# A small addition on GpSimd in place of a bare semaphore increment before each group of gathers

### What does this kernel compute?

```python
h = relu(layernorm(x))
edge_in = concat([h[row], h[col], dist], axis=1)
e = silu(edge_in @ eW1 + eb1)
e = silu(e @ eW2 + eb2)
agg = segment_sum(e, row, num_segments=12500)
out = silu(concat([h, agg], axis=1) @ nW1 + nb1) @ nW2 + nb2
return x + out
```

### What does the change do?

In front of a group's first gather GpSimd's bare increment of `gt` goes. In its place stands a wait until `gt` has the count of the groups before, and an addition of one 128x1 tile to itself, into a new tile `tick` that nothing reads; the addition increments `gt` when it is done. The two waits in front, and the four gathers, stay.

```diff
@@ -148,6 +148,7 @@
         dsum = sb("dsum", [P, CHB], fp32)
+        tick = sb("tick", [P, 1], fp32)
         SI = ga([P, NS], fp32)
@@ -381,7 +382,8 @@
                     if u == 0:
                         ge(e, s["z1"], g - 3)
                         e.wait_ge(s_rec[k], i * 16 + 16)
-                        e.sem_inc(s["gt"], 1)
+                        ge(e, s["gt"], g)
+                        e.tensor_tensor(tick[:, :], pidx[:, :], pidx[:, :], ALU.add).then_inc(s["gt"], 1)
                     e.indirect_dma_start(G[k * U + u], None, q_d,
                                          bass.IndirectOffsetOnAxis(ap=RB[k][:, u, 1:2], axis=0))\
                      .then_inc(s_g[k * U + u], 16)
```

### Where does the old version spend its time?

The page is one execution under the profiler, slowest core; times in us unless marked ns, Lnnn a source line. Parts: engine busy times, 40 slices in busy tenths (PEclk is TensorE's granted clock), DMA queues, the critical chain, the costliest instruction groups (busy, mean ns, idle before and its releaser), DMA issues.

```text
span 3750.2 us, 87058 instructions
## 1 busy us (share of the span) xinstructions
PE 3073.5 (82%) x23941; PEld 2579.9 (69%) x24184; DVE 2358.7 (63%) x7760; ACT 1866.4 (50%) x4061; POOL 2701.5 (72%) x2778
## 2 busy tenths in 40 slices
PE   5688898898886888888888888888888888887678
PEld 4377776677765777777777777777777777776554
DVE  8687778777774566666666666666666666665441
ACT  0376767777775444444444444444444444444321
POOL 0188888888888777777777777777777777777530
PEclk9687878887886999999999999999999999999889
DMA  2000000000000222222222222222222222224992
GB/s 79 3 15 22 17 15 22 17 15 22 17 12 13 55 53 54 53 54 53 54 53 54 53 54 53 54 53 54 53 54 53 54 54 53 54 54 49 38 74 57
DMA packets 379597, 161.57 MB, mean 43 GB/s; under 512 B 324822, under 2 KB 347670, under 8 KB 379478
## 3 DMA queue, kind: packets, MB, share of 16 engines
q0 software_dynamic: 75008, 126.93, 17.5%
q1 hardware_dynamic: 304310, 32.32, 7.0%
q10 hardware_dynamic: 160, 0.85, 0.1%
HBM read 139.38 MB, written 20.53 MB: 43 GB/s over the span
## 4 chain that ended last, share of the span: by engine, by line
PE 73%; issue 15%; DVE 8%; POOL 2%; SPq 1%; DMA 1%; DVEq 0%; POOLq 0%
PE bk L886 13%; PE bk L905 13%; PE bk L896 12%; PE bk L884 8%; PE bk L815 8%; PE bk L874 5%; PE bk L801 2%; PE bk L803 2%; PE bk L802 2%; PE bk L847 2%; PE bk L894 1%; DVE BIG L554 1%; DVE P L459 1%; DVE BIG L519 1%; PE bk L797 1%
## 5 line engine op out<-in xcount | busy, mean ns | idle before, releaser
L385 POOL DMA_INDIRECT GA<-q_d,RB x1876 | 1787.8, 953 | 628.4 <-issue 484.3
L693 DVE SCALAR_TENSOR_TENSOR GA<-c_bc,RB,GA 128x128 f32<-128x128 f32 x1876 | 607.3, 348 | 575.8 <-DMA GA<-q_d,RB 572.5
L884 PE MATMUL bk<-identf,GA 128*128 128x128 f32 x1876 | 538.1, 287 | 384.0 <-issue 379.3
L703 DVE TENSOR_TENSOR BIG<-bk,BIG 128x128 f32 x1876 | 546.2, 291 | 369.3 <-issue 178.3
L1061 ACT ACTIVATE ED<-bk,eb1c 128x512 f32<-128x512 f32 x469 | 322.2, 687 | 902.5 <-PE bk L886 898.4
L886 PE MATMUL bk<-OHS,P 128*128 128x128 bf16 x5628 | 745.7, 226 | 0.1
L886 PEld LDWEIGHTS bk<-OHS,P 128*128 x5628 | 540.4, 96 | 116.8 <-issue 0.2
L366 POOL DMA_INDIRECT rec_d<-BIG,GA x468 | 522.0, 1115 | 110.0 <-issue 81.5
L815 PEld LDWEIGHTS bk<-BIG 128*128 128x128 f32 x3328 | 526.6, 231 | 108.1 <-DVE BIG L554 51.8
L884 PEld LDWEIGHTS bk<-identf,GA 128*128 128x128 f32 x1876 | 266.3, 142 | 458.4 <-issue 458.2
L815 PE MATMUL bk<-BIG 128*128 128x72 f32 x3328 | 519.4, 310 | 48.0 <-DVE BIG L554 34.0
(11 more groups left out here) (182 smaller groups left out, 2975.4 us busy)
## 6 DMA issues: line engine op xcount, KB each, us to landing
GA<-q_d,RB POOLq DMA_INDIRECT x1876, 2.5
RB<-rec_d SPq DMA_DIRECT2D x469, 8.0 KB
rec_d<-BIG,GA POOLq DMA_INDIRECT x468
q_d<-QS SPq DMA_DIRECT2D x14, 448.0 KB, 3.3
rec_d<-ED SPq DMA_DIRECT2D x16, 236.0 KB, 10.4
hT_d<-HT SPq DMA_DIRECT2D x14, 224.0 KB, 2.7
P<-hT_d SPq DMA_DIRECT2D x8, 384.0 KB, 10.1
P<-in_x SPq DMA_DIRECT2D x8, 384.0 KB, 9.3
```

Of the source, the lines that this page charges most:

```text
L385: e.indirect_dma_start(G[k * U + u], None, q_d, bass.IndirectOffsetOnAxis(ap=RB[k][:, u, 1:2], axis=0))\
L693: ins = e.scalar_tensor_tensor(out=G[k * U + u], in0=c_bc[:, :], scalar=RB[k][:, u, 2:3].bitcast(fp32), in1=G[k * U + u], op0=ALU.mult, op ...
L703: e.tensor_tensor(AGG[:, ds(v, P)], banks[6 + k % 2][:, u * P:(u + 1) * P], AGG[:, ds(v, P)], ALU.add).then_inc(s["ad"], 1)
L884: e.matmul(z, G[k * U + u], identf[:, :], is_transpose=True, start=True, stop=False)
```

### What were the times without the change?

| what | value |
|---|---|
| time, median of 3 runs | 3738.8 us (3732.71 to 3740.81) |
| profiled execution, its own time / span | 3751.97 us / 3750.2 us |
| busy share of the span | PE 82%, PEld 69%, DVE 63%, ACT 50%, POOL 72% |
| chain that ended last | PE 73%, issue 15%, DVE 8%, POOL 2% |
| 2000 to 2500 us: busy | PE 414.72, DVE 303.38, ACT 229.94, POOL 378.59 us, granted clock 1.00 |
| gathers of the main loop (L385) | x1876, 953 ns in the mean |

### What was expected?

GpSimd's gathers were taken to set the main loop's pace; one more operation at about 0.14 us a group, times 469, adds 66 us to 3739 us, giving 3805 us, range 3780 to 3850 us.

### Did it help?

Run time went up by 1.4%.

The changed kernel takes 3788.86 us (median of 6 runs, 3784.16 to 3794.95), the kernel before 3739.1 us in the same comparison (6 runs, 3730.85 to 3740.81). The ratio is 1.0141, 95% interval 1.0127 to 1.0155: 1.4% slower.

What follows compares the result with a forecast made beforehand.

Steps and rivals of the forecast that it cites:

- What sets the pace: Main loop: GpSimd's gathers follow at about 1.25 us each, 5.0 us per group; any gain in length goes to the end, 469 times.
- The bare increment cost nothing that can be won back: Before a group's first gather: the waits had been met, and the gather started after the same 0.30 us idle.
- The third wait hides likewise: Before a group's first gather: the added wait on the counter should hide as the two others do.
- The sum of 0.14 us a group times 469 = 66 us: Added GpSimd operation per group: 0.13 us plus 0.01 to 0.02 us, times 469 groups, giving 3739 + 66 = 3805 us.
- The operation's time: Added 128x1 addition on GpSimd: sized at about 0.13 us from the nearest small operation, an iota of 127 ns.
- What the idle and the DMA behind the operation add to that: Between two indirect DMAs of the earlier stage: the pair grows by the operation's own time and about 0.02 us.
- The strongest way to no loss: Between two gathers: the tiny addition runs inside the 0.30 us idle, time stays at 3739 us; chance of the same 0.06.
- The risk named: Addition beside a busy VectorE: 0.1 us of delay per group would add another 47 us.

### Why was the prediction right, and where two errors met?

The forecast was 3805 us, 3780 to 3850, slower with a chance of 0.92. The measured 3788.86 us lies in the range, 9 us above its lower end. That it lies inside is in part luck, since two errors of the sum ran against each other.

**What sets the pace: right.** It said that GpSimd's gathers follow one another at 1.25 us, and that whatever a group of four gains goes to the end. Over the first 440 groups the changed kernel takes 2260.11 us against 2214.76 us before, 0.103 us a group or 45.4 us; the medians differ by 49.8 us. The remaining 4 us are about as large as the scatter of the runs and were not traced.

**The main cause: the addition's own time on GpSimd, as far as the fixed idle between two gathers doesn't hold it.** The addition takes 0.20 us, and 0.30 us of idle become 0.03 in front of it and 0.15 behind it: 0.10 us in each of the 440 groups that GpSimd paces, 45.4 us in all. With the new tile and the third wait alone, and the bare increment back, the kernel took 3733.45 us against 3735.14 before (ratio 0.9991, 0.9975 to 1.0006). With the addition in front of the second gather, where it carries no wait, the kernel still took 42 us more than before. With two additions the first 440 groups took 128.0 us more, and the second addition alone cost 0.19 us a group. Within the changed kernel, additions that took 0.30 us in the mean stood between gathers 1.41 us apart, those of 0.205 us between gathers 1.33 us apart. With a fill of zeros of 0.12 us in place of the addition nothing was lost (ratio 1.0000, 0.9982 to 1.0019). That is not for its length alone: fills that took 0.19 to 0.22 us left the gathers 1.25 us apart too, and why a fill is cheaper than an addition of the same reported length stays open.

**"The bare increment cost nothing that can be won back": right.** The gather behind it started after the same 0.30 us as the others. The third wait hides likewise: with it and the new tile, but without the addition, the kernel took 3733.45 us.

**The sum of 0.14 us a group times 469 = 66 us: too high by 16 us (66 against 49.8), out of three mis-sized terms.** The operation's time was taken from an iota of 128x1, 0.127 us; the addition took 0.205 us in the median and 0.226 in the mean. What the idle and the DMA behind the operation add to that was taken from scatters, 0.02 us more: the idle shrinks by 0.07 us, and the scatter takes 1.05 in place of 0.96 us. With gathers it was 0.10 us less: the idle shrinks by 0.12 us, and the gather takes 0.96 in place of 0.94 us. So one term was 0.08 us too low and the other 0.12 us too high, and the errors partly cancelled: 0.205 - 0.12 + 0.02 is 0.105 us a group in place of 0.14. And the sum multiplied by 469, though only about 440 groups are paced by GpSimd: in the last ones the records arrive late, and the stretch took 195.29 us against 196.40 before.

**The strongest way to no loss, that the addition runs inside the 0.30 us: half right.** About half of it does. A fill of zeros does so wholly, and the loss is gone.

**The risk named, that a busy VectorE holds the operation up: present, and small.** In the changed kernel, of the additions between 1500 and 2500 us, 51 ran into VectorE's comparison that builds the one-hot tiles (128x128, bf16 to bf16); they took 0.28 us in the mean. The about 100 that met neither it nor the weighting of the gathered rows took 0.20 us, and none of them over 0.24. With the addition in front of the second gather none met that comparison in the same stretch, its mean over the whole loop fell from 226 to 206 ns, and the kernel took 42 us more than before in place of 50. So some 0.02 us a group go with this (51 of 195 additions, 0.08 us each), where 0.1 us had been allowed for at the upper end.

The Trainium skill, "SBUF — State Buffer", section "Who interferes with whom", states that VectorE and GpSimd share a port pair, that a `tensor_scalar` of VectorE in a 2-port mode contends with GpSimd, and that the later of the two blocks. The 0.28 against 0.20 us agree with that; no run here shows which mode the comparison ran in.

### What carries over to other kernels?

Where one engine paces a loop with equal operations and a fixed idle between them, price an added instruction by the distance from start to start with and without it, not by its own duration: here an addition of 0.20 us cost 0.10 us, and a fill cost nothing, even where it was reported with 0.20 us. So a price found with one kind of instruction doesn't hold for another of the same reported length. Take that price from the same kind of operation at the same place, since the neighbours' times change with what stands before them (scatters by 0.09 us, gathers by 0.02). And count only the rounds in which that engine sets the pace: here 440 of 469.

### What did the runs show of the hardware that was not expected?

Between two indirect DMAs GpSimd has 0.30 us of idle that isn't lost to a short instruction: a fill of 128x1 elements fits (1.25 us from gather to gather with it and without it, for fills of 0.11 us and of 0.20 us alike), a first addition of that size costs 0.10 us, a second one 0.19 us. The Trainium skill, "Perfetto Trace Analysis", section "GPSIMD Engine Instruction", advises to time GpSimd's instructions by the spacing of their starts and not by the reported duration. The trace agrees: 0.20 us reported, 0.10 us paid.

An addition of one element per partition took 0.205 us in the median, a fill of the same tile 0.117 us. In the timeline of the changed kernel an addition beside VectorE's comparison (L688) looks like this:

```profile
2413.62 0.76 DVE L688 TENSOR_SCALAR OHS<-iob,RB 128x128 bf16<-128x128 bf16 x4 [0.38 <-issue]
2414.28 0.87 DVE L695 SCALAR_TENSOR_TENSOR GA<-c_bc,RB,GA 128x128 f32<-128x128 f32 x3
2414.35 0.32 POOL L386 TENSOR_TENSOR tick<-pidx 128x1 f32<-128x1 f32 x1
```

VectorE's comparison ends at 2414.38 us, when the addition has begun; it takes 0.32 in place of 0.20 us. Between 1500 and 2500 us, the about 45 additions beside the weighting (L695) alone took 0.21 us in the mean, hardly more than undisturbed ones.
